# Building the token columns of the second layer's routing table in two wide VectorE operations

### What does this kernel compute?

```python
E, K, H, F = (64, 6, 512, 192)
T = 2 * 256
CAP = 2 * (T * K // E)
...
flat_e = topk_ids.reshape(-1)
order = jnp.argsort(flat_e)
se = flat_e[order]
pos = jnp.arange(Tn * K) - jnp.searchsorted(se, se, side='left')
tok = order // K
valid = pos < CAP
slot = jnp.where(valid, pos, CAP)
buf = jnp.zeros((E, CAP + 1, H), x.dtype).at[se, slot].set(x[tok])[:, :CAP]
h = jax.nn.silu(jnp.einsum('ech,ehf->ecf', buf, w_gate)) * jnp.einsum('ech,ehf->ecf', buf, w_up)
out = jnp.einsum('ecf,efh->ech', h, w_down)
...
shared = jax.nn.silu(x @ ws_gate) * (x @ ws_up) @ ws_down
return (y + shared).reshape(orig_shape)
```

### What does the change do?

All 16 tiles' `at_col` get a buffer of their own (128 x 6144 values, where six buffers of 128 x 384 rotated). VectorE marks them in one operation and multiplies them by the token numbers in a second one, both before the positions are computed; ScalarE no longer scales columns. `at_row` rotates in three buffers, where it had six. TensorE computes the prefix sums after `gate_up(5)`, where it did so after `gate_up(4)`, and waits once for all columns. VectorE's wait for the zeros stored to the sums stands ahead of the marks, where it stood behind the table.

```diff
--- before.py
+++ after.py
@@ -2136,6 +2136,7 @@
         top = sb("top", [P, NT, 8])
         chosen = work[:, 0:NT * E1].rearrange("p (t e) -> p t e", e=E1)
         code_top, place_top = sb("code_top", [P, NT, 8]), sb("place_top", [P, NT, 8])
+        at_col = sb("at_col", [P, NT, K1, E1], F32R)
         staged = work
 
         w2_raw = staged[0:HF1, 0:2 * D].rearrange("p (f n) -> p f n", f=2)
@@ -2146,9 +2147,8 @@
         spare_row, unused = sb("spare_row", [CAP, 1]), sb("unused", [CAP, E1])
         iota_c = sb("iota_c", [P, CAP])
 
-        NR = 6
+        NR = 3
         at_row = [sb(f"at_row{n}", [P, K1, CAP], F32R) for n in range(NR)]
-        at_col = [sb(f"at_col{n}", [P, K1, E1], F32R) for n in range(NR)]
 
         sem = lambda n: k.sem("s1_" + n)
         s_w2, s_b = sem("w2_loaded"), sem("bias_loaded")
@@ -2159,7 +2159,7 @@
         s_dn, s_ys, s_res = sem("down"), sem("down_copied"), sem("residual")
         s_const, s_r = sem("constants"), sem("route_chain")
         s_sel, s_pre = sem("selected"), sem("prefix")
-        s_row, s_mark, s_col, s_used = sem("rows_made"), sem("cols_marked"), sem("cols_made"), sem("rows_used")
+        s_row, s_col, s_used = sem("rows_made"), sem("cols_made"), sem("rows_used")
         s_tab, s_unused = sem("table_made"), sem("unused_slots")
         s_zeros = sem("zeros_made")
         s_share, s_shared = sem("shares_made"), sem("shares_stored")
@@ -2347,17 +2347,17 @@
                         mm.then_inc(s_pre, 1)
 
                 def table(first, end):
+                    pe.wait_ge(s_col, 1)
                     for i in range(first, end):
-                        pe.wait_ge(s_col, i + 1)
                         pe.wait_ge(s_row, i + 1)
                         for kk in range(K1):
-                            mm = pe.matmul(bank[0][0:CAP, 0:E1], at_row[i % NR][:, kk, :], at_col[i % NR][:, kk, :],
+                            mm = pe.matmul(bank[0][0:CAP, 0:E1], at_row[i % NR][:, kk, :], at_col[:, i, kk, :],
                                            start=i == 0 and kk == 0, stop=i == NT - 1 and kk == K1 - 1)
                         mm.then_inc(s_used, 1)
 
                 def gate_up_and_routes(u):
                     gate_up(u)
-                    if u == 4:
+                    if u == 5:
                         prefix()
                     if u == 6:
                         table(0, 5)
@@ -2385,12 +2385,6 @@
                     act.activation(scores[:, 2 * TC:NT, :].rearrange("p t e -> p (t e)"), bank[7][:, :], ACT.Copy).then_inc(s_sc, 1)
                     act.wait_ge(s_w2, 16)
                     act.activation(w2_hi[:, :, :], w2_raw[:, :, :], ACT.Copy).then_inc(s_whi, 1)
-
-                def scale_columns(first, end):
-                    for i in range(first, end):
-                        act.wait_ge(s_mark, i + 1)
-                        act.activation(at_col[i % NR][:, :, :], at_col[i % NR][:, :, :].bitcast(F32), ACT.Copy,
-                                       scale=tok[:, i:i + 1]).then_inc(s_col, 1)
 
                 def gate_up(u):
                     if u >= 2:
@@ -2405,11 +2399,6 @@
                     act.activation(h_hi[:, u % 2, :], hf[:, u % 2, :], ACT.Copy).then_inc(s_hh, 1)
                     if u == 0:
                         scores_read()
-                    if u == 5:
-                        act.wait_ge(s_const, 7)
-                        scale_columns(0, 10)
-                    if u == 6:
-                        scale_columns(10, NT)
 
                 def down(c):
                     if c == NC - 1:
@@ -2507,13 +2496,14 @@
                     sync()
                     vec.tensor_tensor(share[:, :, :], share[:, :, :], wsum[:, :].unsqueeze(2).to_broadcast([P, NT, E1]),
                                       ALU.mult).then_inc(s_share, 1)
-                    for i in range(NR):
-                        mark_columns(i)
-
-                def mark_columns(i):
-                    shape = [P, K1, E1]
-                    vec.tensor_tensor(at_col[i % NR][:, :, :], codes.unsqueeze(1).to_broadcast(shape),
-                                      code_top[:, i, 0:K1].unsqueeze(2).to_broadcast(shape), ALU.is_equal).then_inc(s_mark, 1)
+                    vec.wait_ge(k.s_sums1, 16 * (NC + 2))
+                    shape = [P, NT, K1, E1]
+                    step(vec.tensor_tensor(at_col[:, :, :, :], codes.unsqueeze(1).unsqueeze(1).to_broadcast(shape),
+                                           code_top[:, :, 0:K1].unsqueeze(3).to_broadcast(shape), ALU.is_equal))
+                    sync()
+                    wide = [P, NT, K1 * E1]
+                    flat_col = at_col[:, :, :, :].rearrange("p t k e -> p t (k e)")
+                    vec.tensor_tensor(flat_col, flat_col.bitcast(F32), tok[:, :].unsqueeze(2).to_broadcast(wide), ALU.mult).then_inc(s_col, 1)
 
                 def positions():
 
@@ -2534,11 +2524,9 @@
                     for i in range(NT):
                         if i >= NR:
                             vec.wait_ge(s_used, i - NR + 1)
-                            mark_columns(i)
                         vec.tensor_tensor(at_row[i % NR][:, :, :], iota_c[:, :].unsqueeze(1).to_broadcast(shape),
                                           posk[:, i, :].unsqueeze(2).to_broadcast(shape), ALU.is_equal).then_inc(s_row, 1)
                     vec.wait_ge(s_used, NT)
-                    vec.wait_ge(k.s_sums1, 16 * (NC + 2))
                     held = bank[0][0:CAP, 0:E1]
                     vec.tensor_scalar(unused[:, :], held, 0.0, spare_row[:, 0:1], ALU.is_equal, ALU.mult).then_inc(s_unused, 1)
                     vec.tensor_scalar(k.token_of[:, :], held, -1.0, 0.0, ALU.add, ALU.max).then_inc(s_tab, 1)
```

### What does the profiler show before the change?

One profiled execution on the slowest core, in us unless ns is written; L12 is line 12 of the kernel. 1 busy time (PEld: TensorE's weight loads), 2 busy tenths in 40 slices (PEclk: granted clock), 3 DMA queues, 4 the chain that ended last, 5 costly groups with the idle time before them and its releaser, 6 DMA issues. The chain is left out here.

```text
span 1562.1 us, 21460 instructions
## 1 busy us (share of the span) xinstructions
PE 1343.2 (86%) x7253; PEld 1105.5 (71%) x7253; DVE 1075.4 (69%) x1809; ACT 737.9 (47%) x1174; POOL 744.8 (48%) x654
## 2 busy tenths in 40 slices
PE   5999869999689999965899879999898899999950
PEld 4787647776477777744899868988666677777740
DVE  5677757332378888866787456776478688888847
ACT  4121023000078888852355444444234588888840
POOL 1445520000288887834664423333055576777734
PEclk9899979999899999986899989999999899999985
DMA  4000030000275657642210010002176899999938
GB/s 169 1 1 27 27 109 28 1 0 0 72 268 183 213 158 262 205 152 77 56 55 15 1 34 4 1 1 81 57 268 227 291 343 334 335 342 338 332 56 322
DMA packets 81810, 212.71 MB, mean 136 GB/s; under 512 B 20425, under 2 KB 23497, under 8 KB 79291
## 3 DMA queue, kind: packets, MB, share of 16 engines
q1 hardware_dynamic: 50075, 133.14, 23.6%
q0 software_dynamic: 31120, 77.38, 17.6%
q10 hardware_dynamic: 528, 1.05, 0.2%
HBM read 208.75 MB, written 46.79 MB: 164 GB/s over the span
## 5 line engine op out<-in xcount | busy, mean ns | idle before, releaser
L66 PE MATMUL bank<-e_w_hi,e_xt_hi 128*96 128x384 f32 (+1 forms) x444 | 168.9, 380 | 3.4 <-DVE e_w_lo L2750 3.4
L68 PE MATMUL bank<-e_w_hi,e_xt_lo 128*96 128x384 f32 (+1 forms) x444 | 161.4, 363 | 0.0
L67 PE MATMUL bank<-e_w_lo,e_xt_hi 128*96 128x384 f32 (+1 forms) x444 | 160.9, 362 | 0.0
L1064 POOL DMA_INDIRECT e_w_raw<-in_w_gate_up,r_load_of x47 | 53.7, 1143 | 215.3 <-issue 215.3
L2639 POOL DMA_INDIRECT sums<-e_y,r_target_of x64 | 105.6, 1650 | 73.9 <-DMA sums<-e_y,r_target_of 39.8
L1189 DVE TENSOR_TENSOR e_w_lo<-e_w_raw,e_w_hi 128x2048 fp32r<-128x2048 f32 x47 | 107.8, 2293 | 33.7 <-ACT e_w_hi L1148 29.6
L231 POOL TENSOR_TENSOR a_read<-a_read_n 128x256 f32<-128x256 f32 x64 | 50.3, 786 | 104.1 <-DVE a_read_n L452 104.1
L1056 POOL DMA_INDIRECT e_xg<-rows,r_token_of x47 | 92.9, 1977 | 14.3 <-issue 14.3
L1770 POOL TENSOR_TENSOR q_g_lo<-q_gf,a_g 128x512 fp32r<-128x512 f32 x32 | 41.6, 1301 | 111.1 <-ACT a_g L1932 111.1
L1148 ACT ACTIVATE e_w_hi<-e_w_raw 128x2048 fp32r<-128x2048 f32 x47 | 89.7, 1909 | 0.0
L66 PE MATMUL bank<-e_w_hi,e_ht_hi 128*96 128x512 f32 (+1 forms) x222 | 87.6, 395 | 2.4 <-DVE e_ht_lo L2762 1.2
(11 more groups left out here) (486 smaller groups left out, 4525.7 us busy)
## 6 DMA issues: line engine op xcount, KB each, us to landing
r_early<-in_w_gate_up SPq DMA_DIRECT2D x38, 768.0 KB
r_early<-in_w_down SPq DMA_DIRECT2D x17, 768.0 KB
results<-e_y SPq DMA_DIRECT2D x47, 256.0 KB
rows<-resid SPq DMA_DIRECT2D x8, 1024.0 KB, 4.4
resid<-in_w_down SPq DMA_DIRECT2D x10, 768.0 KB
resid<-in_w_gate_up SPq DMA_DIRECT2D x10, 768.0 KB
e_w_raw<-in_w_gate_up SPq DMA_DIRECT2D x10, 768.0 KB
r_w_first<-in_w_gate_up SPq DMA_DIRECT2D x6, 768.0 KB
```

Of the source, the lines that this page charges most:

```text
L66: pe.matmul(out, a_hi, b_hi, start=start, stop=False)
L67: pe.matmul(out, a_hi, b_lo, start=False, stop=False)
L68: return pe.matmul(out, a_lo, b_hi, start=False, stop=stop)
L1064: pool.indirect_dma_start(w1_raw[p][:, :], None, io["w_gate_up0"], bass.IndirectOffsetOnAxis(k.load_of[:, c:c + 1], 0), bounds_check=E0 * ...
```

### How fast was the old version?

| | before |
|---|---|
| median of 3 runs | 1566.73 us |
| the profiled execution | 1563.87 us, span 1562.1 us |
| TensorE matmul busy | 1343.2 us (86% of the span) |
| VectorE busy | 1075.4 us (69%) |
| ScalarE busy | 737.9 us (47%) |
| GpSimd busy | 744.8 us (48%) |
| mean granted TensorE clock | 0.933 of full speed |

### What happened to the run time?

The kernel now needs 0.72% more time.

The kernel after the change took 1582.96 us, the median of 19 runs (1572.33 to 1591.81), and the kernel before it 1568.25 us in as many (1563.03 to 1577.77). The ratio is 1.0072 with a 95% interval of 1.0052 to 1.0090, which is 11.3 us slower (8.2 to 14.1). The two medians lie further apart, at 14.7 us (a quotient of 1.0094); over the 52 runs of the kernel after that are on record the median is 1581.1 us. The kernel is slower by any of these numbers, and the text goes by the ratio.

What follows compares the result with a forecast made beforehand. It took TensorE to set the pace, gated by VectorE's table operands and GpSimd's last split. +6.5 for the late table less 2 (down(2)) and 2 (last silu) gave about +2 us: 1568.5 us, range 1563 to 1576.

Steps and rivals of the forecast that it cites:

- the chain: Around the table, TensorE sets the pace, gated by VectorE's operands and, at the last down product, 3.58 us for GpSimd's split.
- the main term: Ahead of the positions, VectorE's wide mark and multiply make TensorE start the table late: +6.5 us in the sum.
- The two wide operations: On VectorE ahead of the positions: about 6.5 us each, 13 together; positions 5 to 7 us late, table about 6.
- only one or two GpSimd operations: At VectorE's two long operations, held-up time is at most one or two GpSimd adds.
- GpSimd's residual adds: Behind the long operations, about 10 us late, costing nothing more as far as TensorE stands waiting for rows already.
- gives 2 us back in down(2): ScalarE's scaling held the reads of down(2) by about 2 us; without it, 2 us are given back.
- The last silu: At 1205.70, it stood behind ScalarE's scaling by about 2 us after its product; 2 us given back.
- The counter-case: Longer idle halves TensorE's clock over down(2), table, gate_up(7); late adds delay gate_up: about 1577 us; slower over 0.5%: 0.16.

### Why was the prediction wrong?

The main cause of the slowdown is the multiply of the columns by the token numbers, which went from ScalarE to VectorE as one operation of 128 x 6144 ahead of the positions. It takes 6.4 us of its own and 7.5 us with its wait for GpSimd, every row mark of the table comes behind it, and TensorE stood idle for 7.61 us ahead of the table. The stage, from its first transpose to the end of the last residual add, took 92.5 us before and 102.8 after. With the scaling back on ScalarE and all else as changed, it took 95.8 us. The second cause is the ring of row buffers, three for six: with five of them the stage took 99.5 us. With both undone it took 91.6 us, against 92.5 before the change.

The prediction named the chain and the sign, about 2 us slower (1568.5 us, range 1563 to 1576), where the kernel became 11.3 us slower (8.2 to 14.1). The mechanism of the main term was right; what failed is the sum around it. It left out the shorter ring of row buffers (3.3 us), counted 2 us back in down(2) where TensorE had lost only 0.50 us, gave the half clock no term in it (1.64 us in the table's first part), and took the late start of the table about a microsecond too small. Step by step:

- **The two wide operations cost 6.5 us each and make the positions 5 to 7 us late; TensorE starts the table 6 us late.** The per-element slope held: 6.41 us without the wait for GpSimd. With the waits the operations took 7.66 and 7.53 us, the positions started 7.6 us later in the stage and the table 7.45 us. The prediction's text has 6 us and its sum 6.5, so the term was 1.5 or 0.95 us too small. Of this 0.76 us is the later begin of the marks, which GpSimd's earlier residual adds held up; the two operations themselves took 15.2 us where the six marks took 8.4, and these 6.8 us lie within the predicted 5 to 7.
- **With long operations only one or two GpSimd operations hold VectorE up.** Right: two did, by some 1.2 us each. Cut into 16 narrow ones, the marks took 13.03 us, not 7.66.
- **GpSimd's residual adds come about 10 us late behind the long operations, and that costs nothing.** The adds did not come late: they started 3.8 us earlier in the stage and ended just as the mark got its turn. Held up were a multiply and a split, and the split that down(2) needs ended 7.5 us later in the stage (at 64.1, not 56.6 us). That it costs nothing was right: with the same marks and multiplies in 16 narrow operations each, that split came 11 us earlier than in the changed kernel, and the stage was 3.5 us longer.
- **ScalarE, free of scaling, gives 2 us back in down(2).** This failed: down(2) took 8.13 us before and 8.14 us after. The reads had been held up by about 2 us, but TensorE had lost only a wait of 0.50 us to that, so there were never 2 us to win. The wait went, and TensorE ran at the half clock (0.50) over more of down(2) than before (for some 5.2 us, before for some 3.3), which took it back.
- **The last silu comes about 2 us earlier behind its product, since ScalarE has no columns to scale.** Right in the silu, nearly right in its net: from the end of gate_up(7) to the start of down(3) it went from 6.66 to 5.10 us, 1.56 us given back. The wait for GpSimd's split shrank from 3.58 to 0.21 us, and 1.04 us went into a new wait for a row. The reason was another one: with the scaling back on ScalarE this stretch took 5.12 us, so it was not the scaling that had held the silu up, but its wait for marks made within the table loop.
- **What was left out: six row buffers became three.** This is the largest error, 3.3 us with no term in the sum at all. With six, VectorE could fill tiles 5 to 9 while TensorE did down(2); with three it stopped after tile 7 and made tiles 8 and 9 only as TensorE freed buffers, just when GpSimd's residual adds wanted turns: five row marks took 6.68 us. Tiles 5 to 9 of the table took 1.27 us more, and the last part waited 1.04 us.
- **The counter-case: the longer idle time drops the clock to half over down(2), the table and gate_up(7), at 1577 us.** The half clock came, mostly not by way of the idle time. After the idle time the table's first part ran at 0.50 and took 4.98 us, not 3.34. But with the idle time filled with matmuls the stage still took 102.4 us: the first part fell to 3.51 us, the clock dropped behind it anyway, and down(2) took 8.72 us. The slow gate_up(7), 7.32 us, began at a granted clock of 0.53 behind the short stop of 1.06 us for a row; with five row buffers the stop was gone, the clock 1.00 and gate_up(7) took 5.74 us. So of what hangs on the idle time, the waiting is the 7.45 us, and its clock only 0.4 us of the stage; the 1.58 us of gate_up(7) belong to the ring.

Against the prediction's sum, +6.5 for the late table less 2 and 2, which is +2.5 us, 0.95 us were missing at the start of the table, 1.64 in its first part, 2.0 in down(2), 1.27 in its second part, 1.58 in gate_up(7) and 0.44 behind it, 7.9 us in all; the stage grew by 10.3.

### What carries over to other kernels?

Work moved from an engine with slack onto the one that the next step waits for costs its full length, however few instructions it is; here ScalarE's scaling ran beside VectorE and was nearly free. A buffer ring that is cut to pay for a bigger tile belongs in the sum as a term of its own: ask which engine worked ahead through it, how many tiles ahead, and whether it still can. Before a freed engine is counted as a gain, look at how long the engine that sets the pace really waited for it (here 0.50 us, not 2), and at what clock the freed stretch runs. The wide mark alone did no harm: with the scaling left on ScalarE and five row buffers the kernel ran as fast as before (ratio 0.9983, 0.9959 to 1.0006).

### What did the runs show of the hardware that was not expected?

- TensorE's granted clock fell to half (1.2 of 2.4 GHz) behind a stretch in which the engine was recorded busy all the time. After 10 us at 1.00 with wide matmuls and 3.5 us of 30 matmuls of 64 columns each it was 0.52, then 0.63. The Trainium skill, "TensorE: Matmul & The Clock Gate", section "What's actually happening", says that the clock depends on how busy the array "has been recently"; the half clock behind 7.6 us of idle time agrees with it, while the drop behind a stretch recorded as 98 to 100% busy cannot be read off the busy time of the profile. It did not follow every such part: behind 30 of the same matmuls in 2.66 us, in the kernel before, the clock stayed at 1.00.
- Behind a stop of 1.06 us between matmuls of 64 columns gate_up(7) began at a granted clock of 0.53 and took 7.32 us; behind the same part without a stop it ran at 1.00 and took 5.74 us. In four kernels with such a stop it took 6.87 to 7.32 us, in three without it 5.74.
- VectorE and GpSimd took turns by whole operations even when one of them lasted 6.4 us: a GpSimd multiply of 1.25 us took 7.61 us, and one long operation lost far less in turns than 16 short ones: the same marks took 7.66 and 13.03 us, and with GpSimd idle 16 short multiplies took 7.59 us against 6.41 for the long one, so that only some 1.2 us of the difference are not turns.
